# Bounds by eight heads, a third weight slot, and halo columns carried between feed-forward tiles

## The diff under test

1. The logit bound is formed twice for each tile, once for heads 0 to 7 and once for heads 8 to 15, each by four chunks of keys and four of queries. The scheduler orders the projections by the same halves.
2. The stream of the feed-forward weights gets a third slot; the ring of queries goes from 10 slots to 9 and that of transposed attention outputs from 11 to 10.
3. The row scales of the quantised activations are stored by one small transfer for each 128 rows, issued by SyncE, where ScalarE issued one for each sequence.
4. In the feed-forward part each tile that doesn't begin a sequence (6 of 8) computes 512 new columns. ScalarE keeps the last two columns of every chunk and copies them in front of the same chunk of the next tile.

```diff
-Q_SLOTS = 10
-TT_SLOTS = 11
+Q_SLOTS = 9
+TT_SLOTS = 10
+WS_SLOTS = 3
...
-        if n % (4 * NP) == 4 * NP - 1:
-            add(("g1", n // (4 * NP)), "act", 0.4, (9, n), ("xqo", n))
+        add(("g1", n), "sp", 0.1, 0, ("xq", n))
...
-            for w, kind in enumerate("KQ"):
-                m = 16 * t + 8 * w + r
-                add(("sq", m), "dve", 0.42, (2, m), (kind + "o", n), when(m >= 4, ("N", m // 4 - 1)),
-                    when(m, ("sq", m - 1)))
         for g in range(4):
             n = 4 * t + g
+            for c in range(4):
+                m = 4 * n + c
+                add(("sq", m), "dve", 0.42, (2, m), ("KQ"[g % 2] + "o", 8 * t + 4 * (g // 2) + c),
+                    when(m >= 4, ("N", m // 4 - 1)), when(m, ("sq", m - 1)))
             add(("N", n), "job", 0, 0, *[("sq", 4 * n + c) for c in range(4)])
-            add(("No", n), "dve", 0.66 if g < 3 else 1.35, (1, n), ("N", n))
-        add(("root", t), "pool", 0.65, (0, t), ("No", 4 * t + 3))
-        add(("bdiag", t), "dve", 0.25, (0, t), ("root", t))
-        add(("B", t), "job", 0, 0, ("bdiag", t))
-        add(("cbias", t), "dve", 0.2, (0, t), ("B", t))
+            add(("No", n), "dve", 1.35 if g % 2 else 0.66, (1, n), ("N", n))
+        for half in range(2):
+            i = 2 * t + half
+            add(("root", i), "pool", 0.65, (0, i), ("No", 4 * t + 2 * half + 1))
+            add(("bdiag", i), "dve", 0.25, (0, i), ("root", i), when(i, ("B", i - 1)))
+            add(("B", i), "job", 0, 0, ("bdiag", i))
+            add(("cbias", i), "dve", 0.2, (0, i), ("B", i))
...
-        back = ("wsum", w - 2) if w < WU + 2 else ("tern", w - WU - 2)
-        add(("wl", w), "sp", 0.256, 0, ("OBout", 1) if w < 2 else back)
+        back = ("wsum", w - WS_SLOTS) if w < WU + WS_SLOTS else ("tern", w - WU - WS_SLOTS)
+        add(("wl", w), "sp", 0.256, 0, ("OBout", 1) if w < WS_SLOTS else back)
...
-        add(("exp", st), "act", (1.14, 0.93, 0.72, 0.5)[o], (1, st), ("logits", st), ("cbias", t))
+        add(("exp", st), "act", (1.14, 0.93, 0.72, 0.5)[o], (1, st), ("logits", st), ("cbias", 2 * t + hp // 4))
...
-        t = n // dict(xT=4, K=8, Q=8, V=8, N=4, B=1, turn=8, O=8, xqT=4, OB=2, W=1)[kind]
-        late = dict(turn=-1.0, B=-0.9, W=-0.8, xT=0.0, N=0.05, K=0.1, Q=0.2, V=0.4, OB=0.9, xqT=0.3, O=0.45)[kind]
-        if kind in ("O", "xqT"):
-            t += 0.5
+        t, r = divmod(n, dict(xT=4, K=8, Q=8, V=8, N=4, B=2, turn=8, O=8, xqT=4, OB=2, W=1)[kind])
         if kind in ("turn", "B", "W"):
-            t = 0
+            return (dict(turn=-1.0, B=-0.9, W=-0.8)[kind], n)
+        late = dict(xT=0.0, N=0.05, K=0.1, Q=0.12, V=0.15, OB=0.9, xqT=0.8, O=0.95)[kind]
+        if kind in ("K", "Q", "V"):
+            late += 0.2 * (r // 4)
...
-                if w in (0, 1):
+                b = w % WS_SLOTS
+                if w < WS_SLOTS:
                     sync.wait_ge(ob_ready, 2)
-                elif w < WU + 2:
-                    sync.wait_ge(wsum_done, w - 1)
+                elif w < WU + WS_SLOTS:
+                    sync.wait_ge(wsum_done, w - WS_SLOTS + 1)
                 else:
-                    sync.wait_ge(tern_done, w - WU - 1)
-                sync.dma_start(out=wst[:, (w % 2) * 512:(w % 2 + 1) * 512],
-                               in_=w_unit(w % WU)).then_inc(ws_loaded[w % 2], 16)
+                    sync.wait_ge(tern_done, w - WU - WS_SLOTS + 1)
+                sync.dma_start(out=wst[:, b * 512:(b + 1) * 512],
+                               in_=w_unit(w % WU)).then_inc(ws_loaded[b], 16)
...
+            def spill_g1(n):
+                s, u = divmod(n, NT)
+                sync.wait_ge(xq_ready, n + 1)
+                sync.dma_start(out=t_g1s[s, u * 128:(u + 1) * 128].rearrange("(p o) -> p o", o=1),
+                               in_=g1col[:, n:n + 1],
+                               allow_slow_non_contiguous=True).then_inc(g1_spilled[s], 16)
...
-                lo = 1 if t == 0 else 0
+                sync.wait_ge(g1_spilled[s], 16 * NT)
+                lo = 1 if t == 0 else 2
...
+                if T % NCT:
+                    for fc in range(8):
+                        h = pe.matmul(hps[:, po:po + 512],
+                                      w1q[:, hc * 1024 + fc * 128:hc * 1024 + (fc + 1) * 128],
+                                      xqt[:, xo + fc * 514 + 2:xo + fc * 514 + 514],
+                                      start=(fc == 0), stop=(fc == 7))
+                    h.then_inc(w1_ps, 1)
+                    return
...
-            def spill_g1(s):
-                act.wait_ge(xq_ready, (s + 1) * NT)
-                act.dma_start(out=t_g1s[s, :].rearrange("(u p) -> p u", p=128),
-                              in_=g1col[:, s * NT:(s + 1) * NT],
-                              allow_slow_non_contiguous=True).then_inc(g1_spilled[s], 16)
...
-                if hp == 0 and kc == 0:
-                    act.wait_ge(cb_ready, t + 1)
+                if hp % 4 == 0 and kc == 0:
+                    act.wait_ge(cb_ready, 2 * t + hp // 4 + 1)
...
+            def bring_halo(C):
+                T, hc = divmod(C, 32)
+                act.wait_ge(halo_kept, 32 * (T - 1 - (T - 1) // NCT) + hc + 1)
+                if C >= HS:
+                    act.wait_ge(taps_out, C - HS + 1)
+                act.activation(Hs[:, (C % HS) * 514:(C % HS) * 514 + 2], halo[:, 2 * hc:2 * hc + 2],
+                               AF.Copy).then_inc(halo_in, 1)
+
+            def keep_halo(C):
+                T, hc = divmod(C, 32)
+                act.wait_ge(h_ready, C + 1)
+                if T % NCT:
+                    act.wait_ge(halo_in, 32 * (T - T // NCT - 1) + hc + 1)
+                act.activation(halo[:, 2 * hc:2 * hc + 2], Hs[:, (C % HS) * 514 + 512:(C % HS) * 514 + 514],
+                               AF.Copy).then_inc(halo_kept, 1)
+
             def middle_tap(C):
-                hc = C % 32
+                T, hc = divmod(C, 32)
                 act.wait_ge(h_ready, C + 1)
+                if T % NCT:
+                    act.wait_ge(halo_in, 32 * (T - T // NCT - 1) + hc + 1)
                 if C >= TS
...
+                if G + 1 < NG and (G + 1) // 32 % NCT:
+                    bring_halo(G + 1)
+                if G < NG and G // 32 % NCT != NCT - 1:
+                    keep_halo(G)
...
+                if T % NCT:
+                    ve.tensor_mul(Hs[:, (G % HS) * 514 + 2:(G % HS) * 514 + 514],
+                                  hps[:, (G % 2) * 1024:(G % 2) * 1024 + 512],
+                                  G1t[:, (T % 2) * 514 + 2:(T % 2) * 514 + 514]).then_inc(h_ready, 1)
+                    return
```

More of the change, by code:

```diff
@@ L143, in plan_front @@
         add(("f1", g), "sp", 0.512, 0, ("K", last), ("Q", last), ("w8sp", 8 * g + 7))
-    add(("fx", 0), "sp", 1.5, 0, ("f1", 0), ("V", last), ("N", 4 * NTL - 1), ("g1", 0))
+    add(("fx", 0), "sp", 1.5, 0, ("f1", 0), ("V", last), ("N", 4 * NTL - 1), ("g1", 4 * NP - 1))
     for g in range(4):
@@ L164, in plan_front @@
                    OB="OBout", W="Wout")
-    LATER = dict(x2sp=5.0, xqsp=5.0, g1=10.0, w8sp=1.0, f1=5.0, fx=5.0, f2=10.0)
+    LATER = dict(x2sp=5.0, xqsp=5.0, g1=6.0, w8sp=1.0, f1=5.0, fx=5.0, f2=10.0)
     events = []
@@ L345, in build_program @@
     xqT = fa("a_xt", [128, 8 * 256], BF16)
-    wst = fa("a_ws", [128, 2 * 512], F32)
+    wst = fa("a_ws", [128, WS_SLOTS * 512], F32)
     wt8 = fa("a_w8", [128, 2 * 512], FP8)
@@ L360, in build_program @@
     zrec = fa("a_zr", [128, 8], F32)
-    nm = fa("a_nm", [8, 16], F32)
+    nm = fa("a_nm", [8, 18], F32)
     bn1 = fa("a_bn1", [128, 24], F32)
@@ L388, in build_program @@
     xr_loaded = [sem(f"xr_loaded{i}") for i in range(XR_SLOTS)]
-    ws_loaded = [sem(f"ws_loaded{i}") for i in range(2)]
+    ws_loaded = [sem(f"ws_loaded{i}") for i in range(WS_SLOTS)]
     vb_ready = sem("vb_ready")
@@ L510, in build_program @@
     cs = fsb("f_cs", [128, D], BF16)
+    halo = fsb("f_ha", [128, 64], F16)
     hps = es_f.enter_context(nc.psum_tensor("f_hp", [128, 2048], F32))
@@ L523, in build_program @@
     mid_out = sem("mid_out")
+    halo_in = sem("halo_in")
+    halo_kept = sem("halo_kept")
     left_out = sem("left_out")
@@ L627, in load_tile @@
                 sync.wait_ge(xq_spilled, 16 * (s + 1) * (NT // 2))
-                sync.wait_ge(g1_spilled[s], 16)
-                lo = 1 if t == 0 else 0
+                sync.wait_ge(g1_spilled[s], 16 * NT)
+                lo = 1 if t == 0 else 2
                 hi = 513 if t == NCT - 1 else 514
@@ L682, in _ @@
                     sync.dma_start(out=vb_f[:, :], in_=t_vb[:, :]).then_inc(late_loaded, 16)
-                    sync.dma_start(out=wst[:, :], in_=t_ob[None, :].broadcast_to([128, D])).then_inc(ob_loaded, 16)
+                    sync.dma_start(out=wst[:, 0:D], in_=t_ob[None, :].broadcast_to([128, D])).then_inc(ob_loaded, 16)
                 if kind == "xl" and n >= 4:
@@ L695, in _ @@
                     spill_xq(n)
```

(61 more changed lines are left out.)

## The computation

```python
x = x + attention(layernorm(x))        # causal, 16 heads, softmax(q k / 8) v, output projection + bias
def bit_linear(x, w):                  # activations to int8 by row, weights to -1, 0, 1 by one scale
    return act_quant(x) @ weight_quant(w).T
h = bit_linear(layernorm(x), w1)       # 1024 -> 4096
h = depthwise_conv1d(h, conv_w, conv_b)  # 3 taps along the sequence, padding 1
h = silu(h)
x = x + bit_linear(h, w2)              # 4096 -> 1024
```

## Baseline

| what | value |
|---|---|
| time, median of 3 (lowest to highest) | 2105.07 us (2099.73 to 2108.58) |
| time of the profiled execution | 2094.5 us |
| its span on the slowest core (7) | 2093.0 us |
| spans of the 8 cores | 2074.6 to 2093.0 us |
| granted TensorE clock, mean, by core | 0.971 to 0.982 |
| busy: TensorE, VectorE, ScalarE | 93%, 74%, 62% of the span |
| shares of the chain that ended last | PE 75%, DVE 7%, DMA 6%, issue 5%, ACT 3% |
| moved by DMA | 182.01 MB |

### One profiled run, no edit

The page is one execution under the profiler, slowest core; times in us unless marked ns, Lnnn a source line. Parts: engine busy times, 40 slices in busy tenths (PEclk is TensorE's granted clock), DMA queues, the critical chain, the costliest instruction groups (busy, mean ns, idle before and its releaser), DMA issues.

```text
span 2093.0 us, 44996 instructions; the slowest of 8 cores (2074.6 to 2093.0 us)
## 1 busy us (share of the span) xinstructions
PE 1937.0 (93%) x15042; PEld 1109.3 (53%) x15042; DVE 1558.1 (74%) x2814; ACT 1292.1 (62%) x1482; POOL 65.3 (3%) x168
## 2 busy tenths in 40 slices
PE   6889999999897999997778999999999999999998
PEld 2434444454443445444436666666666666666653
DVE  2586676685686878767568997988979797988971
ACT  2516768888651768878845765665657465665651
POOL 1110000000000100000000000000000000000000
PEclk9999999999999999999669999999999999999999
DMA  8534444444424343465536101001000101000001
GB/s 154 131 111 144 129 126 137 143 123 133 137 74 91 108 132 111 143 175 156 157 108 102 36 1 56 31 31 56 31 26 31 56 31 56 31 31 31 31 31 51
DMA packets 125695, 182.01 MB, mean 87 GB/s; under 512 B 15648, under 2 KB 64928, under 8 KB 125472
## 3 DMA queue, kind: packets, MB, share of 16 engines
q1 hardware_dynamic: 119040, 170.72, 27.1%
q0 software_dynamic: 2304, 8.39, 2.4%
q10 hardware_dynamic: 4128, 0.02, 0.1%
HBM read 145.52 MB, written 41.96 MB: 90 GB/s over the span
## 4 chain that ended last, share of the span: by engine, by line
PE 75%; DVE 7%; DMA 6%; issue 5%; ACT 3%; DVEq 2%; SPq 1%; POOL 0%; ACTq 0%; POOLq 0%
PE f_op L972 19%; PE f_hp L917 10%; PE f_hp L915 10%; PE a_fp L778 9%; PE a_lp L731 7%; PE a_av L753 6%; PE a_fp L790 4%; PE a_fp L833 4%; DMA w_s<-a_w 2%; ACT a_pt L1020 2%; DMA a_vw<-vw 2%; DMA a_xl<-x 1%; PE a_fp L802 1%; DMA a_xr<-x 1%; DVE a_w L1364 1%
## 5 line engine op out<-in xcount | busy, mean ns | idle before, releaser
L1020 ACT ACTIVATE a_pt<-a_lp,a_cb 128x1024 bf16<-128x1024 f32 (+3 forms) x640 | 607.6, 987 | 116.5 <-PE a_lp L731 106.3
L972 PE MATMUL f_op<-f_w2q,f_hq 128*128 128x512 fp8e4 x2048 | 481.2, 379 | 0.0
L915 PE MATMUL f_hp<-f_xq,f_w1q 128*128 128x257 bf16 x2048 | 476.1, 275 | 3.2 <-DVE f_sm L1464 0.9
L917 PE MATMUL f_hp<-f_xq,f_w1q 128*128 128x257 bf16 x2048 | 477.0, 276 | 0.0
L1069 ACT ACTIVATE f_tp<-f_h,f_cb,f_cw 128x512 f32<-128x512 f16 x256 | 207.3, 810 | 341.8 <-DVE f_h L1426 341.7
L972 PEld LDWEIGHTS f_op<-f_w2q,f_hq 128*128 128x128 f16 x2048 | 200.2, 98 | 194.4
L753 PEld LDWEIGHTS a_av<-a_v,a_pt 128*128 128x128 bf16 x4352 | 202.2, 100 | 160.5 <-issue 100.1
L753 PE MATMUL a_av<-a_v,a_pt 128*128 128x65 bf16 x4352 | 246.5, 198 | 33.1 <-DVE a_pt L1248 15.4
L1426 DVE TENSOR_TENSOR f_h<-f_hp,f_g 128x514 f16<-128x514 f32 x256 | 176.4, 689 | 121.8 <-PE f_hp L917 121.6
L731 PE MATMUL a_lp<-a_q,a_k 64*128 64x512 bf16 (+3 forms) x1280 | 239.4, 371 | 8.7 <-ACT a_pt L1020 7.0
L915 PEld LDWEIGHTS f_hp<-f_xq,f_w1q 128*128 128x128 fp8e4 x2048 | 202.2, 99 | 64.6 <-issue 11.6
(11 more groups left out here) (115 smaller groups left out, 1692.7 us busy)
## 6 DMA issues: line engine op xcount, KB each, us to landing
a_ws<-w SPq DMA_DIRECT2D x256, 256.0 KB, 3.0
a_xr<-x SPq DMA_DIRECT2D x64, 256.0 KB, 3.4
out<-f_ob SPq DMA_DIRECT2D x32, 512.0 KB, 2.8
a_xl<-x SPq DMA_DIRECT2D x30, 512.0 KB, 4.8
x_s<-a_x SPq DMA_DIRECT2D x32, 256.0 KB, 3.6
xq_s<-a_xt SPq DMA_DIRECT2D x16, 512.0 KB, 4.6
w_s<-a_w SPq DMA_DIRECT2D x128, 64.0 KB, 2.9
f_x<-x_s SPq DMA_DIRECT2D x32, 256.0 KB, 3.6
```

Source lines behind the costliest of these rows:

```text
L915: pe.matmul(hps[:, po:po + 257], wsl, xqt[:, xo + fc * 514:xo + fc * 514 + 257], start=(fc == 0), stop=(fc == 7))
L917: h = pe.matmul(hps[:, po + 512:po + 769], wsl, xqt[:, xo + fc * 514 + 257:xo + fc * 514 + 514], start=(fc == 0), stop=(fc == 7))
L972: h = pe.matmul(ops[:, bank * 512:(bank + 1) * 512], hq[:, hc * 512 + v * 128:hc * 512 + (v + 1) * 128], w2q[:, hc * 1024 + oh * 512:hc * ...
L1020: act.activation(ptil[:, (st % 4) * 1024:(st % 4 + 1) * 1024].rearrange("p (h q) -> p h q", h=2)[:, :, o:512], Lps[:, (st % 2) * 1024:(st ...
```

## Expected

The prediction took TensorE alone to set the pace in the feed-forward part. From 2105 us it took 10 us for the halo and 14 us for the front part, giving 2081 us, with a range of 2058 to 2106.

## On the chip

Change in run time: +8.6%.

The changed kernel takes 2284.7 us (median of 4 executions, 2278.83 to 2295.99), against 2105.2 us before: a ratio of 1.0863, with a 95% interval of 1.0833 to 1.0892. It was forecast faster and is 8.6% slower, about 180 us. Some executions of a kernel are slower throughout, with the cores of one die at a lower granted clock (0.83 to 0.92 against 0.97) and a time 4 to 11% longer; all times in this document leave them out.

What follows compares the result with a forecast made beforehand.

Steps and rivals of the forecast that it cites:

- The halo columns: Feed-forward part: eight matmuls of 512 columns replace sixteen of 257 in 192 of 256 chunks; 12 us, net 10 saved.
- the copies in ScalarE's queue: Feed-forward part: two tiny copies per chunk, 0.3 us each, add 19 us to ScalarE's tile; waits eat 2 us.
- its 0.065 us: Feed-forward part: the saving for each changed chunk, from 1.80 us for sixteen matmuls against 1.73 us for eight.
- The new order of the front part: Front part: fewer projections before the first exponentials and three weight slots save 14 us, uncertain by 15 either way.
- idle time of TensorE between 950 and 1050 us: End of attention: what can be won, 13.5 us idle of the first 50 us and 9 of the next.
- the strongest way to the other side: New order, fewer slots and 32 tiny stores lengthen the low-clock stretch by 35 us: 2130 us; slower by over 0.5%: 0.11.
- 32 tiny stores in SyncE's queue: Small row-scale stores, named with the new order and fewer slots as together stalling VectorE or TensorE; no price of their own.

Runs made afterwards that it cites:

- the kernel without row stores: The changed kernel with ScalarE's one store of row scales for each sequence put back in place of the 32 row stores: 2076.9 us, 0.9908 of before.

## Looking back

### Why the prediction was wrong

What made the kernel slower is the third part of the change: 32 stores of 128 neighbouring 4-byte row scales in place of two stores of 2048. With that part alone taken back, the changed kernel took 2076.9 us, 22 us less than the kernel before beside it (0.991); with that part in, it took 2284.7 us, 180 us more. So the row stores cost about 201 us, and everything else in the change gains 22 us.

**The halo columns.** I forecast a gain of 12 us on TensorE, less 2 us for the copies in ScalarE's queue: 10 us. A chunk went from 3.53 to 3.47 us and a tile from 117.8 to 116.2 us, and the part from the first scaling of hidden channels to the end went from 975 to 967 us in the kernel without row stores. The mechanism is right and the size is 8 instead of 10 us. (The two durations that the forecast took its 0.065 us from, 1.80 and 1.73 us, differ by 0.07 us, which would be 13 us and not 12.) The copies take 0.19 and 0.20 us each, less than the 0.3 us that I allowed, and TensorE stays busy for 114.65 of a tile's 116 us.

**The new order of the front part.** I forecast 14 us saved, uncertain by 15. The front part of the kernel without row stores got about 15 us shorter on the slowest core (1118.1 to 1103.4 us). That the numbers meet is in part luck. The forecast wanted to win idle time of TensorE between 950 and 1050 us. There TensorE stood 16.6 us where it had stood 22.5 us, and in the second half the clock was no higher (0.66 against 0.67). These are the windows of the kernel without row stores (us, busy TensorE, weight loads, VectorE, ScalarE, GpSimd, clock, DMA share, GB/s):

```profile
950.00:1000.00 50.00, 45.09 (x490) 24.52 (x489) 28.45 (x66) 44.68 (x49) 2.02 (x5) 0.97 0.66 176
1000.00:1050.00 50.00, 38.29 (x396) 21.27 (x396) 22.73 (x47) 40.64 (x42) 0.00 (x0) 0.66 0.45 137
```

Most of the gain is there before the end of the attention: the first exponential starts at 49.7 instead of 75.6 us, and the last at 1057.6 instead of 1070.5 us. Which of the halved bounds and the third weight slot brought it was not tried apart.

**The row stores.** This is the step that failed. The forecast named "32 tiny stores in SyncE's queue" only in the strongest way to the other side, as one of several things that might together cost 35 us, and gave them no price. I took them for something that occupies a place in a queue. They cost 6.3 us for each store on average, 32 times, 201 us in all, nine times the gain of the rest. The stall is not in the small packets: the median one is on record with 9 ns, and the 128 of the first store of the changed kernel left within 0.3 us. It is in the big transfers around them, loads and stores alike: the store of quantised rows behind one of them took 21.9 us, where the median landing before was 5.7 us. Then VectorE stands because a buffer isn't free, TensorE stands because VectorE does, and the clock falls: mean granted clock 0.935 on the slowest core, against 0.972 before.

Three rivals fell. It is not the new order or the smaller rings: the row stores alone, with every list of the kernel before, cost 105 us. It is not the queue: issued by ScalarE on its own queue they cost 223 us. It is not the number of 4-byte elements: 4096 more of them in SyncE's queue, but 512 bytes apart, left the time at 0.9999 of before (0.9978 to 1.0020), and the changed kernel with the same 4096 in two stores instead of 32 took 2073.8 us. What counts is how many separate bursts (one store, or two in a row) go to neighbouring addresses: 16 bursts cost 92 and 105 us, 32 cost 201 and 223 us.

The Trainium skill, page "DMA: Bandwidth & Descriptors", section "Specifications", says that below 512 bytes the DMA engines read, modify and write back. Neighbouring 4-byte writes from several engines would then have to wait for each other. That elements 512 bytes apart cost nothing (0.9999) fits with it, but that this is the mechanism is only argued. How the writes hold up other transfers for so long stays open. So does the part of the neighbouring core's stores: in the changed kernel the packets that had stood on cores 2 and 3 ended within the same 0.7 us, from 153.56 to 154.18 us, so the two share a stall, but no run stored on one core alone.

The sign was in the trace of the kernel before. ScalarE's own store of row scales was issued at 633.5 us, and in the chain from 620 to 670 us the next load of SyncE, 256 KB that lands in 3.4 us as a rule, takes 17.16 us:

```profile
631.33 1.73 PE a_fp L833 x8
634.12 17.16 DMA a_xr<-x
```

Its windows (us, busy TensorE, weight loads, VectorE, ScalarE, GpSimd, clock, DMA share, GB/s) show the same: 37 GB/s for 16 us, and then a clock of 0.60.

```profile
634.00:650.00 16.00, 8.27 (x42) 3.35 (x42) 6.99 (x13) 0.69 (x1) 1.48 (x4) 0.93 0.45 37
650.00:660.00 10.00, 7.54 (x23) 2.94 (x24) 6.17 (x15) 1.37 (x2) 0.74 (x2) 0.60 0.79 207
```

This stall could be read beside the first of the two stores that the change turned into 32. Beside the second, at 1115.8 us, ScalarE waited 14.7 us for a store of quantised rows, but there the chain is mostly matmuls.

### What to carry to other kernels

A transfer has two prices: its own time, and what it does to the transfers beside it. Before turning one transfer of small elements into many, look at what landed late beside the one that is there, and multiply. That gives an upper bound: here 17 us beside one store, and 201 us and not 550 for 32 of them. If single 4-byte results must go to HBM, collect them into few stores, or lay them apart if the reader can bear it; moving them from SyncE's to ScalarE's queue did not help here.

### What the runs showed of the hardware

- A store of 128 neighbouring 4-byte elements (0.5 KB), or two in a row, cost 5.8 to 7.0 us of the whole program's time, while the median 4-byte packet is on record with 9 ns.
- The same number of elements with 512 bytes between them cost nothing: 2098.4 us against 2098.8 us.
- A store of 2048 such elements, 16 to a partition, also stalls transfers beside it, about as long as one of 128: a load of 256 KB took 17.16 us beside it in the kernel before and 22.88 us where SyncE issued it, and beside stores of 128 the longest transfers shown took 21.88 and 27.33 us. With two of them in all the changed kernel took 2073.8 us.
- Two neighbouring cores (2 and 3) stand together: their packets that had stood ended from 153.56 to 153.82 us and from 153.76 to 154.18 us.
- Halving the number of matmuls at nearly the same columns (16 of 257 to 8 of 512) saved 0.06 us for each chunk at full clock.
